# A normalisation moved into the preceding block, and the experts' gated values produced in transposed layout

## The edit

The end of the first half's normalisation becomes the last VectorE step of layer 0's block, and the first four joins (the output projection of layer 0's attention, added to x) take other places in TensorE's and VectorE's order. In layer 1 the transposition T 0 is placed behind the first of the remaining joins instead of the second. MU takes 128 columns of the weights as the stationary operand and the tokens as the moving one, so that its result has hidden features on the partitions. The HT steps are gone. The routing weights, repeated over the features, are transposed once in three steps (RT, nine tiles in all), and a new VectorE step (GW) multiplies the gated values by them; the multiplication by the up product is one operation where it was four. The weights in memory are ordered to suit. An MU step is planned only when its group's RT tile has been copied, and `UPS_BY_HEADS` has other numbers.

```diff
+EU = P // EG
+WEIGHT_GROUPS = [[0], [1, 2, 3, 4], [5, 6, 7, 8]]
+WEIGHT_SLOT = [0 if m in SHARED else m for m in range(NM)]
+WEIGHT_TURN = [0 if m in SHARED else 1 + (m - 1) // 4 for m in range(NM)]
...
-    pe_at = [PE_STEPS[PE_STEPS.index(("turn", (NG - 1, 0))) + 2], ("exp", (NPR - 1, NE_ - 1)),
-             ("mix", (NG - 1, 1, NT - MIX_PIECES)), ("sum", (NG - 1, 1))]
-    dve_at = [("average", (NG - 1, 0))] * 3 + [("average", (NG - 1, 1))]
+    scores_over = PE_STEPS.index(("exp", (NPR - 1, NE_ - 1)))
+    pe_at = [("exp", (NPR - 1, NE_ - 2)), ("exp", (NPR - 1, NE_ - 1)),
+             next(step for step in PE_STEPS[scores_over:] if step[0] == "mix"), ("mix", (NG - 1, 1, NT - MIX_PIECES))]
     for j in reversed(range(TPC)):
         PE_STEPS.insert(PE_STEPS.index(pe_at[j]) + 1, ("join", j))
-        DVE_STEPS.insert(DVE_STEPS.index(dve_at[j]) + 1, ("join", j))
+        DVE_STEPS.insert(DVE_STEPS.index(("average", (NG - 1, 0))) + 1, ("join", j))
+    DVE_STEPS.append(("norm", 0))
...
+                    if at == 2:
+                        l1.gates_on_vector(dve)
                     if at == 0:
-                        l1.gates_on_vector(dve)
                         dve.wait_ge(downs.added, NT)
                         dve.wait_ge(averaged, (NG - 1) * NC + 1)
                     joins.join(dve, at, bank[:, join_bank(at), 0:D], x)
                     if at == TPC - 1:
                         joins.norms[0].aggregate(dve)
+                elif name == "norm":
+                    dve.wait_ge(summed, NG * NC)
+                    joins.norms[0].finish(dve, x, xn)
...
-UPS_BY_HEADS = (0, 0, 0, 0, 1, 2, 3, 3, 4, 5, 6, 6, 6, 6, 6, 6, 6)
+UPS_BY_HEADS = (0, 1, 1, 1, 2, 3, 4, 4, 4, 5, 5, 5, 6, 7, 7, 7, 8)
...
+        if n == "RT":
+            return [("dve", ("route", 0 if s[1] == 0 else 1))]
+        if n == "MU":
+            return [("dve", ("T", NC - 1)), ("act", ("RT", WEIGHT_TURN[s[1]]))]
         if n == "T":
-        if n == "HT":
-            return [("dve", ("G", s[1]))]
         if n == "DN":
-            return [("act", ("HT", s[1]))]
...
-            return [("dve", ("route", 0 if s[1] in SHARED else 1))] + ([("pe", ("HT", s[1] - 2))] if s[1] >= 2 else [])
+            return [("pe", ("DN", s[1] - 2))] if s[1] >= 2 else []
+        if (e, n) == ("dve", "GW"):
+            return [("act", ("RT", WEIGHT_TURN[s[1]]))]
...
-    start([("dve", ("norm", 0), 2.4, ())], 0.0, ())
+    done["dve", ("norm", 0)] = 0.0
...
-    join = [("join", TPC), ("join", TPC + 1), ("T", 0)] + [("join", j) for j in range(TPC + 2, NT)]
+    join = [("join", TPC), ("T", 0)] + [("join", j) for j in range(TPC + 1, NT)]
...
-    ups, downs = [("MU", m) for m in range(NM)], [(n, m) for m in range(NM) for n in ("HT", "DN")]
+    ups, downs = [("MU", m) for m in range(NM)], [("DN", m) for m in range(NM)]
+    weight_turns = [("RT", n) for n in range(len(WEIGHT_GROUPS))]
...
-    streams = [turns, first, wishes, tails, downs, later, ups]
+    streams = [turns, first, weight_turns, wishes, tails, downs, later, ups]
...
-    hidden, hiddenT = room.take([2, GW]), room.take([2, GW // P, NQ])
+    hidden, weights = room.take([2, GW // P, NQ]), room.take([NEG + 1, NQ])
...
-                    nc.scalar.activation(tanh[:, 0:w], place(step)[:, 0:w], ACT.Tanh, scale=0.5).then_inc(tanh_done, 1)
+                    nc.scalar.activation(tanh[:, 0:w // P, :], place(step)[:, 0:w].rearrange("p (b q) -> p b q", q=NQ),
+                                         ACT.Tanh, scale=0.5).then_inc(tanh_done, 1)
...
-                elif name == "HT":
-                    m = step[1]
+                elif name == "RT":
+                    turned_groups = WEIGHT_GROUPS[step[1]]
                     wait_full(act, step)
-                    if m >= 2:
-                        act.wait_ge(added, m - 1)
-                    nb = HIDDEN_WIDTH[m] // P
-                    nc.scalar.copy(hiddenT[:, m % 2, 0:nb, :], place(step)[:, 0:nb * NQ]
-                                   .rearrange("p (b q) -> p b q", q=NQ)).then_inc(read_out(step), 1)
+                    nc.scalar.copy(weights[:, turned_groups[0]:turned_groups[-1] + 1, :],
+                                   place(step)[:, 0:len(turned_groups) * NQ].rearrange("p (b q) -> p b q", q=NQ)
+                                   ).then_inc(read_out(step), 1)
...
+                route(nc.vector.tensor_copy(weights[:, 0, :], half_gate[:, 0:1].to_broadcast([NQ, P])))
...
+                spread = weights[:, 1:NEG + 1, :].rearrange("p m (e u) -> p (m e) u", u=EU)
+                route(nc.vector.tensor_copy(spread, comb[:].unsqueeze(2).to_broadcast([NQ, NE, EU])))
...
+                    nb = w // P
+
+                    def tile_of(part):
+                        return place(up, part)[:, 0:w].rearrange("p (b q) -> p b q", q=NQ)
+
                     dve.wait_ge(tanh_done, m + 1)
                     if m >= 2:
-                        wait_full(dve, ("HT", m - 2))
-                    nc.vector.scalar_tensor_tensor(hidden[:, m % 2, 0:w], tanh[:, 0:w], 1.0, place(up, 0)[:, 0:w], ALU.add,
-                                                   ALU.mult).then_inc(gated_done, 1)
+                        dve.wait_ge(added, m - 1)
+                    now = hidden[:, m % 2, 0:nb, :]
+                    nc.vector.scalar_tensor_tensor(now, tanh[:, 0:nb, :], 1.0, tile_of(0), ALU.add, ALU.mult
+                                                   ).then_inc(gated_done, 1)
                     dve.wait_ge(gated_done, m + 1)
                     dve.sem_inc(read_out(up, 0))
                     wait_full(dve, up, 1)
-                    parts = [(slice(0, w), half_gate[:, 0:1])] if m in SHARED else [
-                        (slice(e * DMOE, (e + 1) * DMOE), comb[:, (m - 1) * EG + e:(m - 1) * EG + e + 1])
-                        for e in range(EG)]
-                    for cols, weight in parts:
-                        last = nc.vector.scalar_tensor_tensor(hidden[:, m % 2, cols], hidden[:, m % 2, cols], weight,
-                                                              place(up, 1)[:, cols], ALU.mult, ALU.mult)
-                    last.then_inc(hidden_done, 1)
-                    dve.wait_ge(hidden_done, m + 1)
-                    dve.sem_inc(read_out(up, 1))
+                    nc.vector.tensor_tensor(now, now, tile_of(1), ALU.mult).then_inc(read_out(up, 1), 1)
+                elif name == "GW":
+                    m = step[1]
+                    nb = HIDDEN_WIDTH[m] // P
+                    now = hidden[:, m % 2, 0:nb, :]
+                    wait_read(dve, ("MU", m), 1)
+                    wait_read(dve, ("RT", WEIGHT_TURN[m]))
+                    weight = weights[:, WEIGHT_SLOT[m]:WEIGHT_SLOT[m] + 1, :].to_broadcast([P, nb, NQ])
+                    nc.vector.tensor_tensor(now, now, weight, ALU.mult).then_inc(hidden_done, 1)
...
-                        for k in range(KT):
-                            at = (k * 2 + part) * w
-                            last = nc.tensor.matmul(place(step, part)[:, 0:w], xqT[:, k, :], l1.gu[:, m % 2, at:at + w],
-                                                    start=(k == 0), stop=(k == KT - 1))
+                        for b in range(w // P):
+                            for k in range(KT):
+                                at = (k * 2 + part) * w + b * P
+                                last = nc.tensor.matmul(place(step, part)[:, b * NQ:(b + 1) * NQ],
+                                                        l1.gu[:, m % 2, at:at + P], xqT[:, k, :],
+                                                        start=(k == 0), stop=(k == KT - 1))
                         last.then_inc(bank_full, 1)
-                elif name == "HT":
-                    m = step[1]
+                elif name == "RT":
                     wait_empty(pe, step)
-                    pe.wait_ge(hidden_done, m + 1)
-                    for b in range(HIDDEN_WIDTH[m] // P):
-                        last = nc.tensor.transpose(place(step)[:, b * NQ:(b + 1) * NQ],
-                                                   hidden[:, m % 2, b * P:(b + 1) * P], ident[:])
+                    pe.wait_ge(route_step, ROUTED[0 if step[1] == 0 else 1])
+                    for n, m in enumerate(WEIGHT_GROUPS[step[1]]):
+                        last = nc.tensor.transpose(place(step)[:, n * NQ:(n + 1) * NQ], weights[:, m, :], ident[:])
                     last.then_inc(bank_full, 1)
...
                     m = step[1]
 
-                    wait_read(pe, ("HT", m))
+                    pe.wait_ge(hidden_done, m + 1)
                     pe.wait_ge(l1.down_in[m % 2], 16 * (m // 2 + 1))
                     nb = HIDDEN_WIDTH[m] // P
                     for b in range(nb):
-                        last = nc.tensor.matmul(bank[:, OUT_BANK, 0:D], hiddenT[:, m % 2, b, :],
+                        last = nc.tensor.matmul(bank[:, OUT_BANK, 0:D], hidden[:, m % 2, b, :],
```

(41 more changed lines are left out.)

## The computation

```python
x = x + attn0(xn) + ffn0(xn)
xn = layernorm(x)                                    # D = 256
# layer 1: x = x + attn1(xn) + moe(xn)
routing = softmax(x @ gate_w.T)                      # 32 experts
topk_w, topk_idx = top_k(routing, 4)                 # renormalised to sum 1
comb = zeros(T, 32).at[..., topk_idx].add(topk_w)
out = sigmoid(x @ shared_expert_gate_w.T) * ((silu(x @ shared_gate_w.T) * (x @ shared_up_w.T)) @ shared_down_w.T)
for e in range(32):                                  # D_MOE = 96
    gate, up = split(x @ gate_up_proj[e].T)
    out += comb[:, e:e+1] * ((silu(gate) * up) @ down_proj[e].T)
```

## The kernel as it stood

| | before |
|---|---|
| runs, us | 404.98, 405.48 (a third: 454.8) |
| profiled execution, us | 404.96 |
| its span on the slowest core, us | 403.1 (cores 398.6 to 403.1) |
| TensorE busy | 372.7 us, 92% |
| VectorE busy | 252.6 us, 63% |
| ScalarE busy | 188.2 us, 47% |
| TensorE busy, 225 to 403 us | 172.6 of 178 us |
| VectorE busy, 245 to 260 us | 13.44 of 15 us |
| granted TensorE clock, 200 to 403 us | 1.00 in every stretch |

### One profiled run, no edit

The page is one execution under the profiler, slowest core; times in us unless marked ns, Lnnn a source line. Parts: engine busy times, 40 slices in busy tenths (PEclk is TensorE's granted clock), DMA queues, the critical chain, the costliest instruction groups (busy, mean ns, idle before and its releaser), DMA issues. The chain is left out here.

```text
span 403.1 us, 6867 instructions; the slowest of 8 cores (398.6 to 403.1 us)
## 1 busy us (share of the span) xinstructions
PE 372.7 (92%) x2614; PEld 254.8 (63%) x2614; DVE 252.6 (63%) x532; ACT 188.2 (47%) x361; POOL 58.6 (15%) x48
## 2 busy tenths in 40 slices
PE   0496998999999999998998898999999999999996
PEld 0386887877545545545547584785587569746865
DVE  3949996788878777774026878985354634462524
ACT  1342670247757767756644272664343324632410
POOL 0334404520000000000001070752000202000000
PEclk9998998999999999999999999999999999999999
DMA  7914654400330230300921525444246423550200
GB/s 194 333 42 130 211 156 118 98 3 9 75 80 24 60 81 10 74 1 3 293 82 44 214 73 190 111 150 116 77 192 207 132 78 113 170 188 2 66 0 15
DMA packets 17433, 42.46 MB, mean 105 GB/s; under 512 B 4444, under 2 KB 7020, under 8 KB 17144
## 3 DMA queue, kind: packets, MB, share of 16 engines
q1 hardware_dynamic: 17400, 42.02, 34.4%
HBM read 33.09 MB, written 4.33 MB: 93 GB/s over the span
## 5 line engine op out<-in xcount | busy, mean ns | idle before, releaser
L878 DVE TENSOR_REDUCE b_maxes<-bank 128x2 f32<-128x1024 f32 (+2 forms) x96 | 87.0, 953 | 21.7 <-PE bank L933 13.9
L849 ACT ACTIVATE work<-bank 128x512 f32<-128x512 f32 x125 | 69.0, 596 | 40.0 <-PE bank L933 30.7
L1035 PE MATMUL bank<-work,v_all 128*32 128x512 f32 (+3 forms) x336 | 40.2, 495 | 0.0
L1916 POOL TENSOR_TENSOR d_wk_lo<-wk_raw,spare 128x1024 fp32r<-128x1024 f32 x4 | 9.7, 2431 | 153.5 <-DVE acc L270 135.7
L1952 PE MATMUL bank<-xT_hi,spare 128*128 128x512 f32 x64 | 26.3, 411 | 1.6 <-DVE xT_lo L1563 1.6
L1986 PE MATMUL bank<-work,xqT 128*128 128x384 f32 (+1 forms) x80 | 25.9, 468 | 0.0
L1011 PE MATMUL bank<-xT_hi,xT_lo 50*128 50x512 f32 (+3 forms) x120 | 25.6, 426 | 0.2 <-ACT work L849 0.2
L1952 PE MATMUL bank<-xT_hi,d_wk_lo 128*128 128x512 f32 x64 | 25.2, 394 | 0.0
L1952 PE MATMUL bank<-xT_lo,spare 128*128 128x512 f32 x64 | 25.2, 393 | 0.0
L952 PE MATMUL bank<-xT_lo,xT_hi 48*128 48x512 f32 (+3 forms) x120 | 23.6, 405 | 0.6 <-DVE b_maxes L878 0.6
L2053 PE MATMUL bank<-heads,acc 128*128 128x512 f32 (+3 forms) x64 | 24.0, 518 | 0.0
(11 more groups left out here) (209 smaller groups left out, 815.3 us busy)
## 6 DMA issues: line engine op xcount, KB each, us to landing
work<-in_gu SPq DMA_DIRECT2D x8, 768.0 KB, 6.2
work<-in_down SPq DMA_DIRECT2D x8, 384.0 KB, 4.1
wk_raw<-in_w_k SPq DMA_DIRECT2D x4, 512.0 KB, 5.0
work<-in_w_q SPq DMA_DIRECT2D x4, 512.0 KB, 8.9
work<-in_w_v SPq DMA_DIRECT2D x4, 512.0 KB, 3.8
work<-x SPq DMA_DIRECT2D x32, 64.0 KB, 2.4
work<-in_w_o SPq DMA_DIRECT2D x4, 512.0 KB, 5.0
v_all<-x SPq DMA_DIRECT2D x28, 64.0 KB, 2.0
```

What stands on the lines that cost most here:

```text
L849: nc.scalar.activation(probs(head, n), bank[:, E_BANK + t % 3, :], ACT.Exp, scale=SCALE0).then_inc(exped, 1)
L878: last = nc.vector.tensor_reduce(maxes[:, p % 2, c, :, i], bank[:, first:first + 2, col:col + w], AX_X, ALU.max, negate=True)
L1035: last = nc.tensor.matmul(bank[32 * h:32 * h + 32, values_bank(g, c), first - c * CH:end - c * CH], v_all[:, j, g * GH + h, :], src, start ...
```

## Measured

New time over old: 1.0086, so slower.

The changed kernel takes 409.26 us (median of 10 runs), the kernel before 407.02 us beside it: the ratio is 1.0086, with a 95% interval of 1.0065 to 1.0108. The changed kernel is slower by 0.9%, where it had been forecast to be 3.3 us (0.8%) faster, at 402.0 us.

A forecast was written before the change was run, and what follows sets the result against it. TensorE was taken as the bound, busy almost without a gap in layer 1. The terms 1.5 + 1.2 + 0.6 = 3.3 us off 405.3 us gave 402.0 us, range 399.3 to 405.0 us.

The forecast's parts named there:

- The border: At the layers' border, ending the first normalisation in layer 0's last 2.4 us was to give about 1.5 us back.
- The experts' work on TensorE: In layer 1, MU takes 0.8 us more over ten groups, transposes 2.0 us less: 1.2 us less work.
- Stops and fillers: In layer 1, fewer waits for ScalarE's copy, and earlier MU steps filling some TensorE gaps: 0.6 us together.
- The rival named in the forecast: Early MU, G and spreading steps delay VectorE's keys and scores, layer 0 grows a microsecond: 406.5 us; no chance given.

## Review

### Why the prediction was wrong

The main cause of the measured outcome is that both parts of the change lose, though each does what it was made for. With the moved normalisation and joins alone (the border part) the kernel was 0.51% slower than before (0.20 to 0.81%), with the experts' part alone 0.33% (0.05 to 0.62%). On cores whose TensorE kept its upper clock the whole change makes layer 0's block 1.06 us longer and layer 1 1.6 us longer. There the experts' part is the larger loss: alone it makes layer 1 2.1 us longer (187.2 against 185.1 us), since 0.9 us less work meets 2.1 us more gaps and 0.9 us more behind the last matmul. The border part alone adds 1.05 us to layer 0's block and takes up to 0.5 us off layer 1; its larger ratio goes with single cores that fall further behind, 1.9 us on the slowest core of a run where the median core lost 0.7 us.

*The border, forecast to give 1.5 us.* This step failed. The forecast took the last 2.4 us of layer 0's block as free on VectorE, while TensorE and ScalarE close it. They were not free: in VectorE's order the normalisation stands behind the last average of the attention, and the block ends when the last engine is done. In the changed kernel VectorE ended 0.94 us after ScalarE's closing copy. With the joins put back at their old places and only the normalisation left in the block, the block grew by 2.0 us (154.36 against 152.36 us), and TensorE stood idle for 3.04 us there. The joins' new places take 0.94 us off that, 1.06 us remain. In layer 1 the forecast was right about the first key product, 1.24 us sooner; but the second transposition, which waits for the second half's normalisation on the same VectorE, came only 0.46 us sooner, behind a wait of 0.94 us that is new, and the whole of layer 1 gained at most 0.5 us with the border part alone. Moving work across a point where all engines meet paid on one side less than it cost on the other.

*The experts' work on TensorE, forecast at 1.2 us less.* This was right in kind, and 0.3 us off in size. The MU steps (gate and up products) went from 24.41 to 25.17 us (0.76 us more, forecast 0.8 us), the transposes from 2.74 to 1.04 us (1.7 us less, forecast 2.0 us), and with the experts' part alone all steps of layer 1 went from 178.3 to 177.4 us, 0.9 us less. A 128-column matmul with its own stationary tile costs TensorE 0.112 us although each tile's load is recorded with 0.19 us: 224 of them took 25.2 us. The Trainium skill, on the page "TensorE: Matmul & The Clock Gate", section "Step-by-step: what each phase is for", says that the next tile's weights load while the present one's matmul runs; the trace agrees.

*Stops and fillers, forecast to give another 0.6 us.* This step failed with the wrong sign. TensorE's gaps in layer 1 went from 3.3 to 5.4 us, and the time from its last matmul to the end from 3.5 to 4.4 us. The largest new gap, 1.54 us, lies behind the router product and ends 0.10 us after GpSimd has split the next key group's weights, which the next key product needs. The first MU had hidden that wait; under the new condition it must wait until the first weight tile has been made, transposed and copied. Three gaps of 0.26 us ahead of the attention products are new too, and with the transposes went what had filled the wait ahead of the last output product: all ten down steps now lie ahead of it, where one had lain behind it beside VectorE's last additions. With the last two down steps put back there in a variant, the end was 3.5 us again, but 0.99 us of idle time appeared two steps earlier.

*The rival named in the forecast, 406.5 us.* The loss is of its kind, and larger. Its part about layer 0's block, a microsecond longer, came out: 1.06 us. Its part about VectorE holding up scores between 240 and 260 us is not what the changed kernel shows, for there TensorE waits ahead of the key product, for GpSimd's split, and not for VectorE's masking. Waits for VectorE of 2.2 to 4.6 us do appear in four of the variants in which the gap was closed.

*Is the gap the loss?* It was closed in five variants of the changed kernel and in one without the border part, and the kernel never became shorter: layer 1 took 186.7 us with the gap, 192.2 us at the least when the planner was left to place the first MU, 191.3 us and 191.5 us with it moved by hand (both with some microseconds at the lower clock), 188.0 us with the first down step moved back too, and 188.1 us at the least with the old order in the whole stretch. Each time other waits came, which took more than the gap had, the first of them within 34 us: for the new weighing step, for VectorE, or for moves behind a load in SyncE's queue. So the condition on the copied weight tile is where the time is seen, and dropping it does not give the time back with these orders. That the work of VectorE and GpSimd and the queues' orders together bound this stretch is what these runs suggest. VectorE's load alone does not: in this stretch it was busy 87% of the time in the kernel before too, where TensorE's one wait for it was of 1.3 us, and all the other kernels have that one too. That no order could win is not shown. With the old order one wait of 2.24 us, behind a VectorE operation that GpSimd held up, makes up more than the loss against the changed kernel.

*The rest.* The forecast's sum starts from 405.3 us, where the median before was 405.48 us; that changes nothing. The sum on cores at the upper clock is 2.7 us; the measured ratio is worth 3.5 us, and 2.6 to 4.4 us by its interval, so the two may agree. In the profiled execution of the changed kernel three of the eight cores had TensorE at its lower level, 1.2 GHz, for some of the first microseconds of layer 1, right behind the 1.9 us in which TensorE waits for the blocks to change; the kernel before, with 1.0 us there, had none. In the windows of the changed kernel, core 4 has a granted clock of 0.79:

```profile
217.00:225.00 8.00, 6.29 (x25) 5.22 (x25) 4.07 (x12) 2.22 (x3) 2.41 (x1) 0.79 0.74 260
```

and core 3 has 1.00:

```profile
217.00:225.00 8.00, 6.56 (x33) 5.42 (x34) 5.48 (x19) 2.12 (x3) 2.42 (x1) 1.00 0.57 180
```

On the three cores the first key product comes 1.6 us later into layer 1, and since the slowest core sets the time, such a core counts. With the joins put back, where the idle time is 3.0 us, it was five cores of eight; with the border part alone, with the same 1.9 us, none in its one profile. Over all profiles it was none of 24 cores with 1.0 us of idle time there, 10 of 56 with 1.9 us, and 5 of 8 with 3.0 us. But each of those ten had also been at the lower level for 3.4 us some 33 us earlier, in layer 0's block. So the link of idle time and clock is seen, not proved.

### What to carry to other kernels

Work moved ahead of a point where all engines meet is free only if its engine is idle there after its last input has come; ask which engine ends the block last, and add the work to that engine's own end. A busy engine's step that goes away may have been the filler of a wait, so count what will stand in its place, not its length alone. And a hand-tuned or planned order is a joint one: moving one step into a gap shifts what four other in-order queues reach first, so a gap in the trace is not a sum of money.

### What the runs showed of the hardware

VectorE operations whose two tensor inputs both lie in SBUF can be held for as long as a GpSimd operation runs. A 64 x 1 addition of running minima, usually 0.16 us, took 2.24 us when it began 0.3 us behind a GpSimd operation of 2.52 us and ended with it; a weighing step of 128 x 256 elements took 2.43 us beside a GpSimd operation of 2.34 us, where the median of such steps was 0.56 us. Operations that read a PSUM bank and one SBUF tensor kept their 0.68 us beside GpSimd. This is not what makes the change slower: in layer 1 of core 3, three VectorE operations were held up for 2.8 us in all in the kernel before, and three for 1.9 us in the changed one. The Trainium skill, "GPSIMD Engine Reference", section "1. Specifications", states that the SBUF interfaces are shared with VectorE, with contention for its instructions with two SBUF inputs; the trace agrees. The change added ten such steps, the weighing by transposed weights, where the operation that they replace had read the bank of the up product.

Small shifts of the order moved how often the lower clock was granted: in layer 1's first 60 us three cores of eight in the changed kernel, none before, and all eight where TensorE had stood idle for 4.5 us, there from the last microseconds of that wait on. With the experts' part alone it was four of eight, right behind the gap of 1.55 us that follows the router product. What 3.4 us at the lower clock cost depended on the place: 1.6 us ahead of the first key product, 0.1 us behind the router product (layer 1 187.3 to 187.4 us against 187.2 us on the other four cores).
